# Output weights of a decoder layer split ahead of the attention part, and a plain first quad

### What is the reference?

```python
# attention: 32 query heads, 8 key/value heads, head size 128, causal window of 128
q, k, v = x @ wq.T, x @ wk.T, x @ wv.T
o = softmax(mask(q @ k.T / sqrt(128))) @ v
x = layernorm(x + o @ wo.T)                       # wo: (1024, 4096)
# "cross attention": both operands quantised to 0..255, then one product
x = layernorm(x + fake_quant(x) @ fake_quant(ctx))
# feed-forward with ternary weights and truncation to int8
x = layernorm(x + trunc_int8(ffn(x)))
```

### What does the change do?

Three things. (1) The split of wo into high and low parts moves from the attention slots into the projection loop (quads 2 to 17, two heads of 128 x 1024 per quad); both parts are written to DRAM, and attention loads them ready, 2 MB per half (1 MB high, 1 MB low) where it loaded 1 MB raw and split it. (2) Quad 0 is computed by eight plain block products (96 matmuls, not 84) on the four blocks of x; the sums of x for the later quads are made meanwhile, all on VectorE (before, three of four were on GpSimd). (3) The residual rows (4 MB) are loaded in two halves, in slots 4 and 5 of group 0, and the last two quads' products are spread over these slots a little otherwise.

```diff
-SLOT_PRODUCTS = ((0, 1, 2), (3, 4, 5), (6, 7, 8), (9, 10), (11, 12), (13,))
+SLOT_PRODUCTS = ((0, 1, 2), (3, 4, 5), (6, 7, 8), (9, 10, 11), (12,), (13,))
+PLAIN_BLOCKS = (PA11, PS1, PA12, PA22)
+HEADS_FROM = 2
...
+        wo_low = nc.dram_tensor("wo_low", (HKV + 1, GROUP, P, DM), F32).ap()
...
@@ sync
-            def load_out(g, half, heads):
-
-                for h in heads:
-                    wait(sp, wo_low, g * UNITS + (half * GROUP + h + 1 - GROUP))
-                    sp.dma_start(wo_raw[:, h, :], w_att[g, 6 + h][:, half * HALF:(half + 1) * HALF]).then_inc(wo_loaded[h // 2], 16)
+            def load_out(g, half):
+
+                cols = slice(half * HALF, (half + 1) * HALF)
+                if isinstance(g, int) and g == 0:
+                    sp.wait_ge(prod_done, last_product((PS2, PA12)[half]))
+                else:
+                    sp.wait_ge(wo_done, g * 16 + (half * 4 - 4))
+                sp.dma_start(plain(wo_h[half][:, :, :]), wo_high[g + 1, :, :, cols].rearrange("h p n -> p h n")).then_inc(wo_loaded[half], 16)
+                sp.dma_start(plain(wo_l[half][:, :, :]), wo_low[g + 1, :, :, cols].rearrange("h p n -> p h n")).then_inc(wo_loaded[half], 16)
+
+            def load_head(g, h, e, before):
+
+                if before is not None:
+                    sp.wait_ge(wp_low, before)
+                sp.dma_start(wp_raw[e][:, :], w_att[g, 6 + h]).then_inc(wp_loaded[e], 16)
+
+            def keep_head(g, h, e, count):
+                sp.wait_ge(wp_low, count)
+                sp.dma_start(wo_high[g + 1, h], plain(wp_h[e][:, :])).then_inc(wp_kept[e], 16)
+                sp.dma_start(wo_low[g + 1, h], plain(wp_l[e][:, :])).then_inc(wp_kept[e], 16)
...
-                if j == (4 if first else 1):
-                    if first:
-                        sp.wait_ge(prod_done, last_product(PS3))
-                    load_out(g, 0, range(GROUP))
-                if first and j == 5:
-                    sp.wait_ge(prod_done, last_product(PS1))
-                    sp.wait_ge(prod_done, last_product(PA22))
-                    for tile in range(TILES):
-                        sp.dma_start(resid[:, tile, :], x_rows[tile]).then_inc(x_loaded, 16)
-                if j == 5:
-                    load_out(g, 1, (0, 1))
+                if j == 4:
+                    load_out(g, 0)
                 if j == 6:
-                    load_out(g, 1, (2, 3))
+                    load_out(g, 1)
+                if first and j in (4, 5):
+                    sp.wait_ge(prod_done, last_product((PS1, PA22)[j - 4]))
+                    for tile in range((j - 4) * TPB, (j - 3) * TPB):
+                        sp.dma_start(resid[:, tile, :], x_rows[tile]).then_inc(x_loaded[j - 4], 16)
...
             load_quad(1)
-            for n in range(QUADS - 2):
+            load_quad(2)
...
+            for n in range(1, QUADS - 2):
...
                 for i in PRODUCTS:
                     keep(n, i)
+                    if 0 <= head < HQ and i in (PS3, PS4):
+                        e = int(i == PS4)
+                        keep_head(head // GROUP, head % GROUP + e, e, head + e + 1)
+                        if head + 2 < HQ:
+                            load_head((head + 2) // GROUP, (head + 2) % GROUP + e, e, None)
...
@@ tensor
+            def plain_product(k, x_block, into, w, start, stop):
+
+                xh, xl = x_operand(x_block)
+                pe.wait_ge(w_low, block_count(0, w))
+                for c in range(KH):
+                    pe.wait_ge(x_low, x_count(x_block, c))
+                    wh = wb_h[w][:, c * P:(c + 1) * P]
+                    wl = wb_l[w][:, c * P:(c + 1) * P]
+                    pe.matmul(bank(into), wh, chunk(xh, c), start=(start and c == 0), stop=False)
+                    pe.matmul(bank(into), wh, chunk(xl, c), start=False, stop=False)
+                    last = pe.matmul(bank(into), wl, chunk(xh, c), start=False, stop=(stop and c == KH - 1))
+                last.then_inc(prod_done, 1)
...
                 if k == 0 and j == 0:
-                    pe.wait_ge(wo_low, g * UNITS)
+                    pe.wait_ge(wo_loaded[1], g * 32)
                 if k == 0 and j == 6:
...
-                    pe.wait_ge(wo_low, g * UNITS + GROUP)
+                    pe.wait_ge(wo_loaded[0], g * 32 + 32)
...
+            plain_product(0, X11, 0, PA11, True, False)
+            plain_product(1, X11, 7, PS1, True, False)
+            plain_product(2, X12, 1, PA11, True, False)
+            plain_product(3, X12, 6, PS1, True, False)
+            plain_product(4, X21, 0, PA12, False, True)
+            plain_product(5, X21, 7, PA22, False, True)
+            plain_product(6, X22, 1, PA12, False, True)
+            plain_product(7, X22, 6, PA22, False, True)
             for i in FIRST_ORDER:
-                product(0, i, True)
-            for i in PRODUCTS:
-                product(1, i)
+                product(1, i, True)
...
@@ scalar, in the loop over quads
+                        if i in (PS2, PA22):
+                            head_high(r * 2 + odd, int(i == PA22))
...
-                act.wait_ge(wo_loaded[h // 2], g * 64 + (half * 32 + 32))
...
+                    act.wait_ge(wp_kept[e], n * 32 - HEADS_FROM * 32)
+                act.activation(wp_h[e][:, :], wp_raw[e][:, :], ACT.Copy).then_inc(wp_high, 1)
...
@@ gpsimd
-            def third_sum(c):
-
-                x_arrived(pool, X22, c)
-                pool.wait_ge(x_difference, c + 1)
-                pool.tensor_tensor(x_raw(X12, c), x_raw(X22, c), x_raw(X12, c), ALU.subtract).then_inc(x_mixed, 1)
...
+            def head_low(n, e):
+                pool.wait_ge(wp_high, n * 2 + (e + 1 - 2 * HEADS_FROM))
+                pool.tensor_tensor(wp_l[e][:, :], wp_raw[e][:, :], plain(wp_h[e][:, :]), ALU.subtract).then_inc(wp_low, 1)
...
-            def out_low(g, half, h):
-                pool.wait_ge(wo_high, g * UNITS + (half * GROUP + h + 1))
-                pool.tensor_tensor(wo_l[half][:, h, :], wo_raw[:, h, :], plain(wo_h[half][:, h, :]), ALU.subtract).then_inc(wo_low, 1)
...
@@ vector, the start
+            for block in (X11, X12, X21, X22):
+                for c in range(KH):
+                    x_rest(block, c)
             for c in range(KH):
-                x_rest(PA11, c)
-            block_sum(0, 0, 0, PS1)
+                x_sums(PS1, c)
             for c in range(KH):
-                difference(c)
+                dve.wait_ge(x_sum, c + 1)
+                x_sum_rest(PS1, c)
+            for i in (PS1, PS3, PS2, PS4):
+                block_sum(1, 0, 1, i)
             for c in range(KH):
-                x_rest(PS1, c)
...
+                for i in (PS3, PS2, PA22):
+                    x_sums(i, c)
             for i in (PS2, PS3):
                 for c in range(KH):
-                    x_rest(i, c)
-            second_sum(0)
+                    dve.wait_ge(x_sum, KH + 3 * c + 3)
+                    x_sum_rest(i, c)
+            second_sum(1)
             for c in range(KH):
-                x_rest(PA22, c)
-            third_sum(0)
...
```

More of the change, by code:

```diff
@@ L130, in build @@
         c_22 = place("c_22", [P, SEQ], F32)
-        xf_h = place("xf_h", [P, KH, SEQ], F32, xo_at[PA22])
+        xf_h = [place(f"xf_h{i}", [P, KH, SEQ], F32, xo_at[i]) for i in PRODUCTS]
+        b12_h = place("b12_h", [P, KH, SEQ], F32R, at_k)
+        b12_l = place("b12_l", [P, KH, SEQ], F32R, at_k + 8192)
+        wp_raw = [place(f"wp_raw{e}", [P, DM], F32, at_k + e * 4096) for e in range(2)]
+        wp_h = [place(f"wp_h{e}", [P, DM], F32R, at_k + 8192 + e * 4096) for e in range(2)]
+        wp_l = [place(f"wp_l{e}", [P, DM], F32R, at_k + 16384 + e * 4096) for e in range(2)]
         xf_l = [place(f"xf_l{i}", [P, KH, SEQ], F32, xo_at[i] + 8192) for i in PRODUCTS]
@@ L209, in build @@
         prm_ready = sem("prm_ready")
-        x_part = [[sem(f"x_part{i}{c}") for c in range(KH if i == 0 else KH // 2)] for i in range(4)]
+        x_part = [[sem(f"x_part{i}{c}") for c in range((KH, KH // 2, 1, 1)[i])] for i in range(4)]
         x_high = sem("x_high")
         x_low = sem("x_low")
-        x_difference = sem("x_difference")
-        x_mixed = sem("x_mixed")
-        x_loaded = sem("x_loaded")
+        x_sum = sem("x_sum")
+        x_loaded = [sem("x_loaded0"), sem("x_loaded1")]
         first_raw = [sem("first_raw0"), sem("first_raw1"), sem("first_raw2")]
@@ L235, in build @@
         wo_loaded = [sem("wo_loaded0"), sem("wo_loaded1")]
-        wo_high = sem("wo_high")
-        wo_low = sem("wo_low")
+        wp_loaded = [sem("wp_loaded0"), sem("wp_loaded1")]
+        wp_high = sem("wp_high")
+        wp_low = sem("wp_low")
+        wp_kept = [sem("wp_kept0"), sem("wp_kept1")]
         vt_done = sem("vt_done")
@@ L332, in build @@
         g_root = sem("g_root")
-        g_step = sem("g_step")
         g_done = sem("g_done")
@@ L346, in chunk @@
             return ap[:, c, :]
[L348 to L354, removed]
```

(236 more changed lines are left out.)

115 lines of the change are left out of this document (47 added, 68 removed).

### What does the profiler show before the change?

One profiled execution on the slowest core, in us unless ns is written; L12 is line 12 of the kernel. 1 busy time (PEld: TensorE's weight loads), 2 busy tenths in 40 slices (PEclk: granted clock), 3 DMA queues, 4 the chain that ended last, 5 costly groups with the idle time before them and its releaser, 6 DMA issues. The chain is left out here.

```text
span 1679.4 us, 23481 instructions
## 1 busy us (share of the span) xinstructions
PE 1528.3 (91%) x7504; PEld 1243.2 (74%) x7521; DVE 956.9 (57%) x1498; ACT 787.2 (47%) x1601; POOL 874.4 (52%) x800
## 2 busy tenths in 40 slices
PE   3799999999997999999999999979887999999797
PEld 2588888888886788778887777867566888888543
DVE  6633333433355655556555655546855777777588
ACT  2322222222244444544454545542665666766564
POOL 5554444444555555555564656553547766667200
PEclk8799999999998999999999999989998999999899
DMA  4232332323326312121212121310203223333101
GB/s 150 76 113 111 114 112 100 112 112 117 133 82 213 98 64 87 62 87 62 87 62 94 59 91 62 114 38 1 89 1 100 89 99 112 112 112 105 58 38 64
DMA packets 61970, 150.98 MB, mean 90 GB/s; under 512 B 7392, under 2 KB 7776, under 8 KB 61920
## 3 DMA queue, kind: packets, MB, share of 16 engines
q1 hardware_dynamic: 61920, 150.37, 25.9%
HBM read 119.93 MB, written 30.41 MB: 90 GB/s over the span
## 5 line engine op out<-in xcount | busy, mean ns | idle before, releaser
L736 PE MATMUL ps<-xo_h,wb_h 128*128 128x512 f32 x672 | 268.7, 400 | 34.7 <-DVE xo_l L1811 32.1
L961 PE MATMUL ps<-xt_h,w_h 128*128 128x512 f32 x704 | 277.7, 394 | 14.0 <-ACT w_h L1323 14.0
L804 PE MATMUL ps<-wo_h,o_h 128*128 128x512 f32 x512 | 219.9, 430 | 66.8 <-POOL wo_l L1637 61.2
L962 PE MATMUL ps<-xt_l,w_h 128*128 128x512 f32 x704 | 276.5, 393 | 0.0
L737 PE MATMUL ps<-xo_l,wb_h 128*128 128x512 f32 x672 | 266.6, 397 | 0.0
L738 PE MATMUL ps<-xo_h,wb_l 128*128 128x512 f32 x672 | 266.5, 397 | 0.0
L1644 POOL TENSOR_TENSOR pm_l<-pt_l,upto 128x512 fp32r<-128x512 f32 x64 | 83.0, 1297 | 281.3 <-DVE pt_l L1898 281.3
L805 PE MATMUL ps<-wo_l,o_h 128*128 128x512 f32 x512 | 211.7, 413 | 0.0
L806 PE MATMUL ps<-wo_h,o_l 128*128 128x512 f32 x512 | 211.6, 413 | 0.0
L736 PEld LDWEIGHTS ps<-xo_h,wb_h 128*128 128x128 f32 x672 | 128.9, 192 | 69.1 <-POOL wb_l L1599 20.5
L1908 DVE TENSOR_TENSOR resid<-ps,resid 128x512 f32<-128x512 f32 x128 | 88.4, 691 | 158.0 <-PE ps L806 148.4
(11 more groups left out here) (166 smaller groups left out, 3316.9 us busy)
## 6 DMA issues: line engine op xcount, KB each, us to landing
raw<-w_att SPq DMA_DIRECT2D x47, 512.0 KB, 4.1
q_rows<-c SPq DMA_DIRECT2D x64, 256.0 KB, 2.0
q_raw<-q_rows SPq DMA_DIRECT2D x64, 256.0 KB, 2.6
wo_raw<-w_att SPq DMA_DIRECT2D x64, 256.0 KB, 4.2
w_raw<-w_gu SPq DMA_DIRECT2D x22, 512.0 KB, 4.6
resid<-w_gu SPq DMA_DIRECT2D x22, 512.0 KB, 4.4
d_raw<-w_down SPq DMA_DIRECT2D x22, 512.0 KB, 3.2
ctx_raw<-ctx_rows SPq DMA_DIRECT2D x16, 512.0 KB, 4.3
```

The source lines that it names most:

```text
L736: pe.matmul(prod_ps[i], wh, chunk(xo_h[i], c), start=(i in OPENS and c == 0), stop=False, skip_group_check=True)
L804: pe.matmul(into, oh, wo_h[half][:, h, :], start=(h == 0), stop=False)
L961: pe.matmul(dst, w, xt_h[:, c, rows], start=(c == 0), stop=False)
L962: last = pe.matmul(dst, w, xt_l[:, c, rows], start=False, stop=(c == DC - 1))
```

### What were the times without the change?

| what | value |
|---|---|
| median of 3 runs | 1681.37 us |
| profiled execution | 1681.13 us, its span 1679.4 us |
| TensorE busy | 1528.3 us (91%), 7504 matmuls |
| VectorE busy | 956.9 us (57%) |
| ScalarE busy | 787.2 us (47%) |
| GpSimd busy | 874.4 us (52%) |
| mean granted clock of TensorE | 0.953 |
| DMA | 150.98 MB, mean 90 GB/s |

### What was predicted before the run?

TensorE was taken to bound the kernel, so its standstills count. 1681 us less 90 for attention, less 18 for the start, plus 6 for a remaining wait in group 0 gave 1579 us, range 1562 to 1602.

### Faster or slower?

New time over old: 0.9212, so faster.

The kernel after takes 1547.99 us (median of 4 runs, 1546.86 to 1549.36), before 1680.26 us in the same runs: ratio 0.9212, 95% interval 0.9196 to 0.9228. That is 132 us, where 102 were forecast, and it lies outside the range of 1562 to 1602 us. The profiled execution took 1546.86 us, with a span of 1545.1 us.

What follows compares the result with a forecast made beforehand.

Steps and rivals of the forecast that it cites:

- the main mechanism: Attention: TensorE stands still ahead of the output products, waiting 61.2 us for GpSimd's low halves of the output weights.
- 84 us net for attention (90 less 6): Attention: removing the splits gives back about 90 us; 6 us are left for a remaining wait in group 0.
- 18 us for the start: Start: TensorE works through plain quad 0 while sums are made; second quad done about 18 us earlier net.
- each us of waiting costs 1.6 us: Attention, 660 to 1060 us: slower-clock matmuls follow waits, so the stage loses 59 us, 1.6 times its idle time.
- 6 us more for a wait for loads: Attention, group 0: 4 MB of output weights beside 4 MB of residual rows, 6 us left for a remaining wait.
- the splits would hide there: Projection part: the moved splits hide, with GpSimd at three quarters and DMA at about 280 GB/s, below 359.
- The feared queueing of stores: Projection part: head stores delay results' stores, 16 quads lose 8 us each, giving 1707 us; chance of slower 0.04.

### Why was the prediction wrong?

The direction and the main mechanism were right, the size was not: 102 us were forecast and 132 measured. Undoing one part of the change at a time gives 94.2 us for the output weights in attention, 29.1 us for the start and 8.6 us for waits ahead of the feed-forward, together 131.9 us. Forecast were 84 us net for attention (90 less 6), 18 us for the start and nothing for the feed-forward. So three terms were too small, by 10.2, 11.1 and 8.6 us.

**Attention: the mechanism held, its size was discounted twice.** The main cause of the gain is that TensorE no longer waits in attention for GpSimd's low halves of the output weights. With the splits put back into attention alone, the kernel took 1642.2 us instead of 1548.0, with 60.9 us of such waits. It is the wait, not the work: with the same splits done in attention but read by nobody, TensorE ran 2404 matmuls from 600 to 1000 us without a gap, against 2407, and the kernel took 1561.9 us, 11.6 us of it in waits for the loads of the ready parts.

The prediction read from matmul rates that each us of waiting costs 1.6 us, since slower matmuls follow. Measured were 94.2 us for 60.9 us, 1.55. (A wait of 5.3 us ahead of the same products, put down to no engine by the profile, came and went with them; with it the ratio is 1.42.) The rate gave 98 us, 4 too many. The prediction lowered this to 90 because group 0, the first of attention's eight, still loads its weights, and then took off 6 us more for a wait for loads in the same group. That wait did not come: after, TensorE stood idle 1.2 us ahead of the output products in the whole span.

**The clock.** A wait of 3.78 us in the kernel before brought the granted clock from 1.00 to 0.50 (2.4 to 1.2 GHz), and the next 4 us held 9 large matmuls, 0.43 us apart instead of 0.23. From 660 to 1060 us the granted clock was 0.95 before, from 600 to 1000 us it was 1.00 after. With the splits put back, the same 7516 matmuls kept TensorE busy 33.0 us longer, on top of 62.4 us more of idle time. The Trainium skill, "TensorE: Matmul & The Clock Gate", section on HAM oscillation, describes a kernel in which the DMA wait ahead of each tile makes that tile start at the low clock. The trace agrees, with waits for GpSimd in place of DMA waits: the 3.78 us wait was followed by matmuls at 0.50.

**The start: mis-sized, 18 us forecast, 29.1 measured.** The step was that plain products let TensorE work while the operand sums are made, with VectorE's sums still setting the end. That is what happened, but the 18 us had no working behind them, and the trace of the kernel before held one. In the projection loop 664 matmuls ran in 150 us; at that rate the 127 matmuls that TensorE had done by 80 us need 29 us, so 51 us were lost in the start. After, 271 matmuls were done by 80 us, which need 61 us, so 19 us were lost. The difference, less 2.7 us for the 12 extra matmuls, is 30 us, close to the 29.1 measured.

Two things made it. A plain product needs only its own part of the weights, where every block of the old first quad (two weight tiles by two batches) waited for three loads, so TensorE began at 6.2 us instead of 16.9. And VectorE's operations were shorter: from 20 to 40 us GpSimd was busy 18.1 us before and 8.6 us after, and a VectorE operation took 1.7 us beside GpSimd and about 0.65 us with GpSimd idle. VectorE's sums still held TensorE up, once, for 6.1 us up to 41.7 us. With the plain quad kept and three of the four sums back on GpSimd the kernel took 1554.4 us: 6.5 us come from moving the sums, the other 22.6 (against 1577.05 with the whole old start) from the plain quad, in spite of its 12 extra matmuls. How much of the 6.5 us is slower operations, and how much is GpSimd reaching the weights' low parts later (TensorE waited 11.8 us for these, where it had waited 0.8 for them and 6.1 for VectorE's sums), is open.

The Trainium skill, "SBUF — State Buffer", section "SBUF: two separate sides", says that a VectorE operation with two SBUF inputs and a GpSimd operation that reads SBUF take a port pair under an exclusive lock: whichever starts first holds it for its whole instruction, and the other waits. The trace agrees roughly: in turn, one operation of each would take 1.95 us (0.65 and 1.3 alone), an estimate from the traces, and up to 1.7 us was measured for either beside the other.

**Feed-forward: a step left out, 8.6 us.** The change also touches waits at the first units of the feed-forward, which neither the list of its parts nor the printed diff shows. Before, ScalarE's first activation waited for the last tile of the cross product, for its rows and for the last low part of x2 (the feed-forward's input), and GpSimd's first check for that last low part too. After, the first two waits come later, ahead of ScalarE's first work on the down projection, and the other two are gone. TensorE waited 10.5 us for new weights at this place before and 2.4 us after. With the four waits put back alone the kernel took 1556.6 us and TensorE waited 10.6 us again. The prediction priced this at nothing; which of the four waits it was has not been separated.

**Projections: right.** It was forecast that the splits would hide there, at three quarters of GpSimd's time and 280 GB/s. Measured: 107.8 of 150 us, 280 GB/s, and 663 matmuls in 150 us against 664. The feared queueing of stores, which would have made the kernel slower, did not show.

### What carries over to other kernels?

Price a gap of TensorE by the rate of matmuls in its stage, not by its idle time alone: here that gave 98 us for 94.2 measured, where the waits alone were 61. Take off a doubt once, and only with a row behind it. Price a start the same way, by the time that its matmuls would need at the loop's rate. Work that only prepares constants for a tight stage can go into one where the engines and the queue have room, even at the price of more transfers. And read a diff to its end for waits that disappear or move: here one of 10.5 us stood in the profile before.

### What did the runs show of the hardware beyond that?

Transfers of 280 GB/s through 150 us of dense matmuls left the matmul rate as it was (663 against 664). A two-input operation of VectorE on 128 x 512 float32 took about 0.65 us alone and 1.7 us beside one of GpSimd, whose own went from 1.3 us to 1.6 or 1.7. So one operation more on GpSimd can slow one of VectorE by 1.05 us (1.7 less 0.65), more than the 0.65 us that VectorE would have taken for the work itself.
